# Causal attention with row maxima read from the transposed scores, batch by batch

### Which function is being tuned?

```python
y = einsum('bnd,hde->bhne', x, Wkqv) + bkqv        # k: 128, q: 128, v: 8 columns a head
A = einsum('bhnd,bhmd->bhnm', q, k) / sqrt(128)
A = softmax(where(tril, A, -inf))
x = layernorm(x + (A @ v).reshape(B, N, D) @ Wp + bp)
gates = top2(softmax(ln(x) @ router_w.T + router_b))   # renormalised
y_e = gelu(ln_e(x) @ W1_e.T + B1_e) @ W2_e.T + B2_e    # 8 experts
out = layernorm(x + sum_e gates_e * y_e)
```

### What was edited?

Attention is unrolled in Python, with the batch outside and the heads inside. The row scores and the select on GpSimd go. The transposed scores of step k go to one of two sets of three banks; the causal mask is added there by a bf16 product of the identity with a matrix of large negative values. VectorE reduces each 32 keys by 32 queries with `apply_transpose`, then over the key tiles; TensorE transposes the result into a spare part of the third bank, and VectorE takes the maximum over the remaining groups, adds the query terms (which come through a small DRAM buffer) and makes the shift. GpSimd spreads it over 512 columns. TensorE adds it with four products of 32 rows each, behind the first key tile of step k+1. The values of four steps are applied in four pieces, one in each later step. Projection, norm and transposition of batches 0 to 2 are put into the steps of the next batch (`MID_AT`), those of batch 3 between the first units of the experts. `t_hi` and `t_lo` have three buffers and not four, and the value weights are split into fp32r parts.

```diff
+MID_AT = {}
+for _b in range(B):
+    for _at, _name in ((13, "O0"), (21, "O1"), (22, "A"), (23, "C"), (24, "S"), (25, "Z"), (26, "G")):
+        if 16 * _b + _at < G:
+            MID_AT.setdefault(16 * _b + _at, []).append((_name, _b))
...
-                    pool.wait_ge(s_exp, s.g + 1)
-                    pool.sem_inc(s_seen, 1)
-                    for at in (0, 7 * P):
-                        stride = 4 * P if at == 0 else P
-                        view = p32[:, s.r % NP, at:at + 2 * stride].rearrange("p (a n) -> p a n", a=2)[:, :, 0:P]
-                        ins = pool.affine_select(out=view, in_=view, compare_op=ALU.is_ge, fill=0.0, base=0,
-                                                 pattern=[[0, 2], [1, P]], channel_multiplier=-1)
-                    ins.then_inc(s_mask, 1)
...
+            def spread_shift(k):
+                pool.wait_ge(s_shift, k + 1)
+                wait(pool, s_shifted, k - 1)
+                pool.tensor_tensor(diag[k % 2][:].rearrange("p (c i) -> p c i", i=QG), pick[:].unsqueeze(2).to_broadcast([P, NQ, QG]),
+                                   shift[:, k % 2, :].unsqueeze(1).to_broadcast([P, NQ, QG]), ALU.mult).then_inc(s_diag, 1)
...
-                    for j in range(JT):
-                        bk, at = R_AT[j]
-                        n = (j + 1) * P
-                        ins = dve.tensor_tensor_reduce(row_scratch[:, bk, at:at + n], ps_rows[:, bk, at:at + n], causal_row[:, N - n:N], 1.0, 2 * MASKED,
-                                                       ALU.add, ALU.max, row_max[:, s.r % 4, j:j + 1])
-                    ins.then_inc(s_max, 1)
...
+            def key_maxima(dst, src):
+                return dve.tensor_reduce(dst, src.rearrange("p (c i) -> p c i", i=QG), AX.X, ALU.max, apply_transpose=True)
...
+                s = ps_s[k % 2]
+                dve.wait_ge(s_key[0], k + 1)
+                key_maxima(part_max[:, 0, :], s[:, 0, :])
+                dve.wait_ge(s_key[1], k + 1)
+                key_maxima(part_max[:, 3, 12:16], s[:, 1, 0:P])
+                key_maxima(part_max[:, 1, 4:16], s[:, 1, P:N])
+                dve.wait_ge(s_key[2], k + 1)
+                key_maxima(part_max[:, 2, 8:16], s[:, 2, 0:2 * P]).then_inc(s_part, 1)
+                dve.wait_ge(s_part, k + 1)
+                dve.tensor_reduce(group_max[k % 2][:, :, 0:NQ], part_max[:].rearrange("p m c -> p c m").unsqueeze(1).to_broadcast([P, 4, NQ, JT]),
+                                  AX.X, ALU.max).then_inc(s_gmax, 1)
+                b, h = batch_of(k), head_of(k)
+                dve.wait_ge(s_gmaxT, k + 1)
+                dve.tensor_reduce(row_max[:], s[:, 2, SPARE:SPARE + P].rearrange("p (a i) -> p i a", a=4), AX.X, ALU.max).then_inc(s_max, 1)
+                if h == 0:
+                    dve.wait_ge(s_cin[b], 64)
+                dve.wait_ge(s_max, k + 1)
+                dve.tensor_tensor(row_tot[:], row_max[:], c_all[:, b, h, :], ALU.add).then_inc(s_tot, 1)
+                dve.wait_ge(s_tot, k + 1)
+                wait(dve, s_diag, k - 1)
+                dve.tensor_tensor(shift[:, k % 2, :], c_all[:, b, h, :], row_tot[:], ALU.subtract).then_inc(s_shift, 1)
+                if k + 2 < G:
+                    save_t_lo(k + 2)
...
+            def key_tile(g, m, dst, start=True):
+                b = batch_of(g)
+                q0 = m * P
+                return three(dst, [w[:, b * N + q0:b * N + q0 + P] for w in xt], [w[:, g % TB, q0:N] for w in t_s], start=start, stop=False)
+            def add_shift(g):
+                s, d = ps_s[g % 2], diag[g % 2]
+                pe.wait_ge(s_diag, g + 1)
+                pe.matmul(s[:, 0, :], onesr[0:QG, :], d[0:QG, :], start=False, stop=True, skip_group_check=True)
+                pe.matmul(s[:, 1, 0:P], onesr[QG:2 * QG, :], d[QG:2 * QG, 3 * P:N], start=False, stop=True, skip_group_check=True)
+                pe.matmul(s[:, 2, 0:2 * P], onesr[2 * QG:3 * QG, :], d[2 * QG:3 * QG, 2 * P:N], start=False, stop=True, skip_group_check=True)
+                pe.matmul(s[:, 1, P:N], onesr[QG:2 * QG, :], d[QG:2 * QG, P:N], start=False, stop=True, skip_group_check=True).then_inc(s_shifted, 1)
...
+            def values(n, m):
+                b, quad = n // 4, n % 4
+                if m == 0:
+                    pe.wait_ge(s_exp, 4 * n + 4)
+                    if n == 0:
+                        pe.wait_ge(s_sdve, dve_done(JOBS - 1))
+                    if quad % 2 == 0:
+                        wait(pe, s_osave, n // 2)
+                w = (JT - m) * P
+                for a in range(4):
+                    g = 4 * n + a
+                    ins = pe.matmul(ps_o[a * QG:(a + 1) * QG, m * P:N], v_all[:, head_of(g), b * JT + m, :],
+                                    p32[:, g % NP, T_AT[m]:T_AT[m] + w], start=(m == 0 and quad % 2 == 0), stop=(m == JT - 1 and quad % 2 == 1))
+                ins.then_inc(s_pv, 1)
...
+            def spare_work(k, name, b):
+                pe.wait_ge(s_exp, k)
+                if name in ("O0", "O1"):
+                    rows_of_heads(2 * b + int(name[1]), spare_bank(k))
+                elif name == "A":
+                    transpose_sa(b, spare_bank(k))
+                elif name == "C":
+                    project(b, spare_bank(k))
+                elif name == "G":
+                    transpose_z(b, spare_bank(k))
+            def spare_bank_free(k):
+                for name, b in MID_AT.get(k - 1, []):
+                    if name in ("O0", "O1"):
+                        pe.wait_ge(s_sa, 2 * b + int(name[1]) + 1)
+                    elif name == "A":
+                        pe.wait_ge(s_saT, b + 1)
+                    elif name == "C":
+                        pe.wait_ge(s_xpre, b + 1)
+                    elif name == "G":
+                        pe.wait_ge(s_zlo, b + 1)
...
-                s = k.at(-1)
-                if s.real:
-                    pe.wait_ge(s_thi, s.g + 1)
-                    wait(pe, s_max, s.g)
-                    for j in reversed(range(JT)):
-                        bk, at = R_AT[j]
-                        ins = pe.matmul(ps_rows[:, bk, at:at + (j + 1) * P], t_s[0][:, s.r % 4, j * P:(j + 1) * P],
-                                        xt[0][:, s.b * N:s.b * N + (j + 1) * P], start=(at == 0), stop=(j != 2))
-                    ins.then_inc(s_rowsc, 1)
...
-                    for key_tiles in ((0,), (1, 3), (2,)):
-                        for m in key_tiles:
-                            n = (JT - m) * P
-                            q0 = m * P
-                            three(sT[:, T_AT[m]:T_AT[m] + n], [w[:, s.b * N + q0:s.b * N + q0 + P] for w in xt],
-                                  [w[:, s.r % 4, q0:N] for w in t_s], start=(m == key_tiles[0]), stop=False)
-                        if 0 in key_tiles:
-                            pe.wait_ge(s_diag, s.g + 1)
-                        m = key_tiles[0]
-                        n = sum(JT - m for m in key_tiles) * P
-                        ins = pe.matmul(sT[:, T_AT[m]:T_AT[m] + n], onesr[:], tiles[:, m * P:m * P + n], start=False, stop=True)
-                    ins.then_inc(s_sT, 1)
...
+                s = ps_s[k % 2]
+                wait(pe, s_exp, k - 1)
+                pe.wait_ge(s_tlo, k + 1)
+                key_tile(k, 0, s[:, 0, :])
+                pe.matmul(s[:, 0, 0:P], ident_b[:], above[:, 0, :], start=False, stop=True).then_inc(s_key[0], 1)
+                if k >= 1:
+                    add_shift(k - 1)
+                key_tile(k, 3, s[:, 1, 0:P])
+                key_tile(k, 1, s[:, 1, P:N], start=False)
+                pe.matmul(s[:, 1, 0:2 * P], ident_b[:], above[:].rearrange("p a n -> p (a n)"), start=False, stop=True).then_inc(s_key[1], 1)
+                spare_bank_free(k)
+                key_tile(k, 2, s[:, 2, 0:2 * P])
+                pe.matmul(s[:, 2, 0:P], ident_b[:], above[:, 0, :], start=False, stop=True).then_inc(s_key[2], 1)
+                if k + 2 < G:
+                    fold(k + 2)
+                pe.wait_ge(s_gmax, k + 1)
+                pe.matmul(s[:, 2, SPARE:SPARE + P], group_max[k % 2][:].rearrange("p r c -> p (r c)"), ident[:],
+                          start=False, stop=True, is_transpose=True, skip_group_check=True).then_inc(s_gmaxT, 1)
+                if piece_at(k):
+                    values(*piece_at(k))
+                for name, b in MID_AT.get(k, []):
+                    spare_work(k, name, b)
```

More of the change, by code:

```diff
@@ L32 @@
 G = H * B
-BLK = JT * (JT + 1) // 2
-SC = BLK * P
-VS = 32
+QG = 32
+NQ = N // QG
 NP = 8
+TB = 3
+VW = DH + 1
 VC = H * DH + H
@@ L39 @@
 MASKED = -1e30
+LOWEST = -3e38
 P_SCALE = float(np.log(64.0))
-T_AT = {0: 0, 1: 4 * P, 3: 7 * P, 2: 8 * P}
-R_AT = {3: (0, 0), 2: (1, 0), 0: (1, 3 * P), 1: (2, 0)}
+T_AT = {0: 0, 3: 4 * P, 1: 5 * P, 2: 8 * P}
+SC = 10 * P
+SPARE = 2 * P
+HEAD_AT = [8 * (s // 4 % 2) + 4 * (s // 8) + s % 4 for s in range(H)]
 C_BK, C_BQ, C_LS, C_B2 = 0, H, 2 * H, 2 * H + E
@@ L55 @@
 R_ALL = R_RB + E
```

(225 more changed lines are left out.)

424 lines of the change are left out of this document (162 added, 262 removed).

### What did one profiled run look like?

One profiled execution on the slowest core, in us unless ns is written; L12 is line 12 of the kernel. 1 busy time (PEld: TensorE's weight loads), 2 busy tenths in 40 slices (PEclk: granted clock), 3 DMA queues, 4 the chain that ended last, 5 costly groups with the idle time before them and its releaser, 6 DMA issues.

```text
span 560.7 us, 9984 instructions
## 1 busy us (share of the span) xinstructions
PE 522.1 (93%) x3044; PEld 422.0 (75%) x3044; DVE 357.1 (64%) x964; ACT 328.4 (59%) x453; POOL 294.4 (52%) x530
## 2 busy tenths in 40 slices
PE   4989999999999999999999975899999999999992
PEld 4977877877877787778777853788787888888781
DVE  5465455555555455455546534897889778787876
ACT  2225445444444444444444532578899999999983
POOL 1345555555554644565546541488594524337734
PEclk9799999999999999999999999899999999999997
DMA  8610000000000000000000000103603303212002
GB/s 286 196 48 2 30 31 0 29 29 28 1 29 29 14 14 29 29 0 29 29 29 0 19 2 15 43 0 86 175 28 132 120 13 131 71 60 77 0 2 75
DMA packets 22840, 27.42 MB, mean 49 GB/s; under 512 B 3712, under 2 KB 16256, under 8 KB 22048
## 3 DMA queue, kind: packets, MB, share of 16 engines
q1 hardware_dynamic: 22528, 26.08, 14.7%
q10 hardware_dynamic: 288, 1.05, 0.5%
HBM read 19.72 MB, written 1.11 MB: 37 GB/s over the span
## 4 chain that ended last, share of the span: by engine, by line
PE 77%; ACT 10%; DVE 5%; issue 3%; POOL 3%; DMA 1%; POOLq 0%; DVEq 0%; SPq 0%; ACTq 0%
PE ps_sT L1032 13%; PE ps_sT L1034 12%; PE ps_sT L1033 12%; ACT p L723 8%; PE ps_sT L1091 7%; PE bank L1057 7%; PE bank L1032 4%; PE bank L1034 4%; PE bank L1033 4%; PE ps_rows L1045 3%; DVE h_lo L991 1%; PE bank L1065 1%; DMA wkT<-in_wkT 1%; PE ps_rows L1032 1%; PE ps_rows L1033 1%
## 5 line engine op out<-in xcount | busy, mean ns | idle before, releaser
L824 DVE CUSTOM_DVE_ANT_0 saT<-ps_rows,causal_row 128x128 bf16<-128x128 f32 (+3 forms) x256 | 110.4, 487 | 105.3 <-PE ps_rows L1045 105.3
L723 ACT ACTIVATE p<-ps_sT,p_bias 128x1280 f32<-128x1280 f32 x64 | 85.1, 1330 | 129.6 <-PE ps_sT L1091 129.6
L991 DVE TENSOR_TENSOR h_lo<-h,h_hi 128x512 fp32r<-128x512 f32 x128 | 102.7, 809 | 31.5 <-ACT h_hi L793 30.2
L572 POOL TENSOR_SCALAR_AFFINE_SELECT p<-p 128x256 f32<-128x256 f32 x128 | 49.2, 409 | 101.1 <-ACT p L723 101.1
L1032 PE MATMUL ps_sT<-t_hi,xt_hi 128*128 128x512 f32 (+3 forms) x256 | 81.4, 318 | 7.0 <-ACT p L723 7.0
L793 ACT ACTIVATE h_hi<-h 128x512 fp32r<-128x512 f32 x128 | 81.0, 633 | 4.1
L1034 PE MATMUL ps_sT<-t_hi,xt_lo 128*128 128x512 f32 (+3 forms) x256 | 82.4, 322 | 0.0
L1033 PE MATMUL ps_sT<-t_lo,xt_hi 128*128 128x512 f32 (+3 forms) x256 | 82.3, 322 | 0.0
L690 POOL TENSOR_TENSOR acc<-acc,y_g 128x512 f32<-128x512 f32 x27 | 45.1, 1671 | 63.9 <-DVE y_g L1015 63.7
L1091 PE MATMUL ps_sT<-diag,onesr 128*128 128x512 f32 (+1 forms) x192 | 72.0, 375 | 0.0
L590 POOL TENSOR_TENSOR diag<-ident,shift 128x512 fp32r<-128x512 f32 x64 | 66.7, 1043 | 5.0
(11 more groups left out here) (171 smaller groups left out, 980.1 us busy)
## 6 DMA issues: line engine op xcount, KB each, us to landing
gate_b<-gates_by_expert SPq DMA_DIRECT2D x6, 1024.0 KB, 4.7
v_cur<-v_all SPq DMA_DIRECT2D x16, 256.0 KB, 2.3
w_raw<-in_w1T SPq DMA_DIRECT2D x8, 256.0 KB, 5.1
w_raw<-in_w2T SPq DMA_DIRECT2D x8, 256.0 KB, 5.5
w_rows<-in_w SPq DMA_DIRECT2D x8, 256.0 KB, 5.7
gate_b<-gates_by_expert SPq DMA_DIRECT2D x8, 256.0 KB, 4.2
m_cur<-m_all SPq DMA_DIRECT2D x15, 128.0 KB, 2.0
wkT<-in_wkT SPq DMA_DIRECT2D x2, 516.0 KB, 7.2
```

The costliest lines, as they stand in the source:

```text
L572: ins = pool.affine_select(out=view, in_=view, compare_op=ALU.is_ge, fill=0.0, base=0, pattern=[[0, 2], [1, P]], channel_multiplier=-1)
L723: act.activation(p32[:, s.r % NP, :], sT, ACT.Exp, bias=p_bias[:], scale=float(D) ** -0.5).then_inc(s_exp, 1)
L824: ins = dve.tensor_tensor_reduce(row_scratch[:, bk, at:at + n], ps_rows[:, bk, at:at + n], causal_row[:, N - n:N], 1.0, 2 * MASKED, ALU.ad ...
L991: dve.tensor_tensor(h_lo[:, v.r % NH, :], h32[:, v.r % NH, :], h_hi[:, v.r % NH, :].bitcast(f32), ALU.subtract).then_inc(s_hlo, 1)
```

### What were the times without the change?

| | |
|---|---|
| median of 3 runs | 566.83 us (560.64 to 567.45) |
| profiled execution | 562.44 us, its span 560.7 us |
| busy PE / DVE / ACT / POOL | 522.1 / 357.1 / 328.4 / 294.4 us (93 / 64 / 59 / 52%) |
| mean granted clock of TensorE | 0.981 of full speed |
| chain that ended last | PE 77%, ACT 10%, DVE 5%, issue 3%, POOL 3% |
| exponential of a step, ACT 128x1280 | 1330 ns |
| low part of t, DVE 128x512 | 748 ns |
| a transpose, 128x128 of fp32 | 276 ns, its weight load 140 ns |
| reciprocal, DVE 128x16 from PSUM | 248 ns |
| shift and total, POOL 128x4 each | about 200 ns each |

### Did it help?

The kernel now needs 12.5% more time.

The changed kernel takes 638.69 us (median of 4 runs, 630.76 to 643.14) against 567.04 us: 1.125 times the time before (95% interval 1.111 to 1.139), 72 us more. The profiled execution took 630.76 us with a span of 629.0 us and a mean granted clock of 0.97; the other three had clocks of 0.944 to 0.959.

A forecast was written before the change was run, and what follows sets the result against it. The prediction took TensorE's issue to bound attention before, and a ring of dependent work to set the new step at 5.3 us. From 566.8 us, plus 36, plus 8, minus 15, it reached about 596 us, range 562 to 622.

The forecast's parts named there:

- TensorE's issue bounds attention before: Attention before the change: TensorE sets the step, 4.74 us on average; by issue alone the new step stays near 4.4.
- A ring through transpose, row maximum, spread, shift products, key tiles, reductions and back: Attention steps after the change: dependent work closes from step to step because TensorE's queue is in order; 5.5 us summed.
- The sum of that ring: New attention step: 5.5 us, perhaps 5.2 with overlaps, taken as 5.3; 64 times 0.56 is 36 us more.
- The reductions behind the key tiles: VectorE's last reductions in a new attention step, partly behind the 384-column one: 0.7 us.
- Group maximum and hand-over: End of the new attention step, before the next transpose: 0.35 us and 0.15 us.
- The other five terms: New attention step: transpose 0.4 us, VectorE's small operations 0.75, hand-over and spread 0.17 and 1.04, shift columns 0.6, key tiles 1.35.
- cut by 0.2 for overlaps: New attention step: overlaps and shift products on separate row groups may bring 5.5 us to 5.2; 5.3 was taken.
- Shift products on separate row groups: TensorE's adding of the shift in attention: with overlaps, may help bring the step from 5.5 to 5.2 us.
- Batch work in the steps: Attention steps: work of finished batches inside them puts some 8 us into the ring.
- The work between attention and experts: After attention, TensorE was busy 18.6 of 30 us; three batches will be through that work by then: 15 us less.

### Why was the prediction too low?

The main cause is a closed chain of dependent work from step to step: the shift of step k is added behind the first key tile of step k+1, and the other key tiles of k+1, whose maxima the next shift needs, stand behind it in TensorE's in-order queue. With only that addition moved behind the last key tile, all work kept, the kernel took 571.1 us where the changed one takes 638.7 and the one before 564.9 to 567.0. The chain makes a plain step 5.85 us long against 4.24 for a step without values before; on average a step went from 4.70 to 5.99 us, 81 us over 63 steps. With the addition moved it was 5.01 us, so 61 of the 81 us are the price of that place in the queue. The other 20 are the net cost of all else that the change brought to the steps (masks, transpose, batch work, unrolled code), which no run takes apart.

Forecast were 596 us (562 to 622), slower; measured were 638.7. Point by point:

- *TensorE's issue bounds attention before; by issue alone the new step would be 4.4 us.* Right for before only in the main: TensorE was busy 93%, but a plain step there closed over the exponential, which ended at 207.68 just ahead of the next scores at 207.82. For the new step 4.4 was too low: with the addition moved, steps with the smallest value piece were 4.5 us long, and the average was 5.0, with TensorE busy 176.8 of 180 us.
- *A ring through transpose, row maximum, spread, shift products, key tiles, reductions and back.* Right, and shown: making the spread on GpSimd 0.48 us longer made each plain step 0.48 longer (5.85 to 6.33 us, the span 665.0). Taking 0.5 us of VectorE's work that lies outside the ring changed nothing (span 629.9 against 629.0). The Trainium skill, "Perfetto Trace Analysis", Identifying the Most-Contended Engine, would begin with the engine of the highest occupancy, and has TensorE judged by its weight loads rather than its matmuls. In this case that points to VectorE (70% busy, TensorE's weight loads 60%), where 0.5 us less a step changed nothing, while an operation of GpSimd (31%) had a full share in the time.
- *The sum of that ring, 5.5 us, taken as 5.3.* This is the step that failed. The reductions behind the key tiles were put at 0.7 us, as if most were hidden; they cost 1.15, since the three of them start only when the mask of key tiles 3 and 1 is in (317, 541 and 409 ns alone, 1.11 together). Group maximum and hand-over were put at 0.5 and cost 0.64; the operation, 256 columns in and 64 out, took 0.58 alone. The other five terms came to 4.3 in the forecast and 4.05 in the trace, partly by luck: 1.35 us was meant for three key tiles with masks, but the last, key tile 2, runs beside the reductions, and two of them with their mask and the hand-over to VectorE took 1.28. The sum of 5.5 was then cut by 0.2 for overlaps; the ring is 5.84. Against 5.3 this is 0.55 us in each of 64 steps, 35 of the 43 us missed.
- *Shift products on separate row groups might save something.* They did, 0.48 us for 1,280 columns where about 0.6 was forecast. The cut of 0.2 was to cover this too.
- *Batch work in the steps, 8 us more.* The total fits by luck: 63 plain steps of 5.85 would be 368.6 us and the stretch is 377.3, 8.8 more, but only 4.3 of that is in steps with batch work or next to them. The other 4.5 are four steps of 6.86 to 7.17 us at a granted clock of about 0.75, which the forecast did not have.
- *The work between attention and experts, 15 us less.* Right: measured 14.8 (from the last spread to the end 217.5 us against 232.3).
- Not forecast: the start, 2.2 us later, and about 3 us by which the medians lie further apart than the profiled spans; the runs that were slower than the profiled one had lower clocks, but none of them has a trace, so this rest is open.

A second ring lies just below the first. With the spread cut by 0.65 us the span fell by 24 us and not by 40, because TensorE's transpose, value piece and first key tile then came last in most steps: 5.36 us behind a piece of 256 columns, 5.56 behind 384 and 5.78 behind 512. Only behind one of 128 columns was the whole cut seen, 5.20 us.

### What carries over to other kernels?

Where one engine's in-order queue both feeds a chain on the other engines and waits for its result, follow the chain once around to the same instruction of the next step and add up every operation and hand-over; a step cannot be shorter than that sum, whatever the busy shares say. Do not take "overlap" off that sum before each overlap has been laid on the timeline: an operation is hidden only if it starts before the last input of the ring arrives. The remedy to look at first is the place in the queue where the result is taken up, here behind three more key tiles, and only then shorter operations, since a second ring may lie close below, here 1 to 8%.

### What did the runs show of the hardware?

- VectorE's reduction with transposition reads fp32 scores from PSUM at about the rate of its plain column operations: 317, 409, 541 and 711 ns for 128, 256, 384 and 512 columns, against 292, 420, 553 and 685 ns for the masked row maxima of the kernel before. The Trainium skill, "VectorE: DVE Perf Modes", The perf-mode tier table, has `tensor_reduce` at its 1x rate for every source; the trace agrees for the transposing form, with 0.39 us for 384 columns more, 1.03 ns each, where the same table's 1x entry for `tensor_tensor` in fp32 is 2293 ns for 2048 elements, 1.12 ns each.
- Products of 32 rows share the array: of the four shift products three start at the same time, 214.41, and the next key tile follows 0.48 us later, for 1,280 columns. In the kernel before, three full products of 1,280 columns in all took their turn at 0.50 ns a column. The Trainium skill, "TensorE: Matmul & The Clock Gate", Packing small matmuls, says that such tiles run concurrently; the trace agrees for the three, and the fourth, which uses the rows of the second, starts 0.17 us later.
- A lower granted clock lengthens even a step that a ring over three engines sets: at 0.76 the changed kernel's steps took 6.86 to 6.97 us and not 5.85. From the shift products to the first of the three reductions behind them it was 2.77 us (249.55 to 252.32) against 1.76 (214.41 to 216.17).
- TensorE's granted clock in the first 40 us differs between runs with the same start-up. Where the shift was added last it was 0.50 from 20 to 30 us, the lower of its two levels (1.2 of 2.4 GHz) throughout, and 0.65 from 30 to 40; in the changed kernel 0.77 and 1.00. In both TensorE had been busy about 2 of the first 10 us and all of the next 10. The first spread came at 40.3 and not 34.2 us, so single runs are better compared stretch by stretch.
